# Expert weights loaded over the context's halves and split ahead of the mixture, with a new order of value steps, exponentials and output transposition

## What was changed

- XT_hi and XT_lo become views of a buffer W_mid that outlives cross attention. Experts 6 to 11 are loaded into it as soon as the last pair's value projections are done, while its 17 steps run; experts 12 to 16 are loaded from the start of self attention.
- 12 pieces (experts 6 and 7) are split in the last pair's steps, 7 pieces in the output projection of cross attention, 7 in self attention, and 22 are left for the mixture, one or two to a turn.
- In each pair one value step moves from ahead of the last rough scores to behind the first two true scores, and the transposition of the last pair's output and its copy move from step 1 to step 12.
- In self attention the scale goes into the mask of the queries, and the maximum is negated by the reduction, so one VectorE instruction (nmx from mx) in each of 8 steps is gone. Eight spare matmuls are put between its first steps.

```diff
--- before.py
+++ after.py
@@ -73,8 +73,12 @@
 VALUES = (2, 1, 2, 1, 2, 1, 2, 3)
 EARLY_V = NS - 1
 WEIGHT_STEPS = (4, 7, 10)
-EXPERT_STEPS = (2, 3, 5, 6, 8, 9)
-OUTPUT_STEP = 1
+EXPERT_STEPS = (3, 5, 6, 8, 9, 11)
+OUTPUT_STEP = 12
+
+LAST_STEPS = (4, 5, 6, 7, 8, 9, 11, 12, 13, 14, 15, 16)
+
+OUTPUT_PIECES = ((8, 0), (8, 1), (8, 2), (8, 3), (9, 0), (9, 1), (9, 2))
 
 
 def unit_width(u):
@@ -101,8 +105,9 @@
         O = sb("O", [P, 2, IH, 2 * XDH], F32)
         OT = sb("OT", [P, INNER // P, NLAT], F32)
         Wout = sb("Wout", [P, INNER // P, D], F32)
-        XT_hi = sb("XT_hi", [P, DC, NTOK], F16)
-        XT_lo = sb("XT_lo", [P, DC, NTOK], F16)
+
+        XT = experts.mid[:, :, :, :, :].rearrange("p x w c n -> p (x w c n)").bitcast(F16)
+        XT_hi, XT_lo = (XT[:, i * DC * NTOK:(i + 1) * DC * NTOK].rearrange("p (c n) -> p c n", c=DC) for i in range(2))
         W_raw = sb("Wqkv_raw", [P, DC, 3, P], F32)
         W_hi = sb("Wqkv_hi", [P, 2, DC, 3, P], F16)
         W_lo = sb("Wqkv_lo", [P, 2, DC, 3, P], F16)
@@ -339,6 +344,9 @@
                     experts.load_one(sp, ins, p)
                 elif p == experts.EARLY:
                     experts.load_small(sp, ins)
+            sp.wait_ge(v_proj, PAIRS * NS)
+            for x in range(experts.EARLY, experts.EARLY + experts.MID):
+                experts.load_one(sp, ins, x)
 
         @block.gpsimd
         def _(pool):
@@ -509,21 +517,23 @@
                         for s in range(v, v + VALUES[u - 2]):
                             value_step(s)
                         v += VALUES[u - 2]
-                    for s in range(v, EARLY_V - 1):
+                    for s in range(v, EARLY_V - 2):
                         value_step(s)
                     act.wait_ge(row_sum, p + 1)
                     nc.scalar.copy(QB[64:65, 0, :], psK[0:1, 0, 0:NLAT]).then_inc(row_ready2, 1)
-                    value_step(EARLY_V - 1)
+                    value_step(EARLY_V - 2)
                     for s in range(NS):
                         prob_step(s, s % 2)
-                        if s == 0:
-                            value_step(EARLY_V)
+                        if 1 <= s <= 2:
+                            value_step(EARLY_V - 2 + s)
                         if s == OUTPUT_STEP and p > 0:
                             output_step(p - 1)
                         if p + 1 < PAIRS and s in WEIGHT_STEPS:
                             weight_step(WEIGHT_STEPS.index(s))
                         if 1 <= p <= experts.EARLY and s in EXPERT_STEPS:
                             experts.high(nc, act, p - 1, EXPERT_STEPS.index(s))
+                        if p == PAIRS - 1 and s in LAST_STEPS:
+                            experts.high(nc, act, experts.EARLY + LAST_STEPS.index(s) // 6, LAST_STEPS.index(s) % 6)
                     if p + 1 < PAIRS:
                         start_pair(p + 1)
 
@@ -531,6 +541,8 @@
             main()
 
             nc.scalar.activation(spare[:, 3:4], ident[:, 0:1], ACT.Sqrt)
+            for x, i in OUTPUT_PIECES:
+                experts.high(nc, act, x, i)
             output_step(PAIRS - 1)
 
         @block.vector
@@ -687,8 +699,12 @@
                             weight_step(WEIGHT_STEPS.index(s - 1))
                         if 1 <= p <= experts.EARLY and s - 1 in EXPERT_STEPS:
                             experts.low(nc, dve, p - 1, EXPERT_STEPS.index(s - 1))
+                        if p == PAIRS - 1 and s - 1 in LAST_STEPS:
+                            experts.low(nc, dve, experts.EARLY + LAST_STEPS.index(s - 1) // 6, LAST_STEPS.index(s - 1) % 6)
                     if p + 1 < PAIRS:
                         start_pair(p + 1)
+                    else:
+                        experts.low(nc, dve, experts.EARLY + 1, 5)
 
                     dve.wait_ge(pv, at + NS)
                     nc.vector.tensor_copy(o_sum[:, :, :, :], acc[:, :, :, 0:XDH]).then_inc(sums_copied, 1)
@@ -704,6 +720,8 @@
                                             ALU.mult).then_inc(o_done, 1)
 
             def output():
+                for x, i in OUTPUT_PIECES:
+                    experts.low(nc, dve, x, i)
                 for i in range(IH):
                     dve.wait_ge(o_proj, i + 1)
                     nc.vector.tensor_tensor(xs[:, i, :], psS[:, i, 0:D], xs[:, i, :], ALU.add).then_inc(x_done, 1)
@@ -847,7 +865,7 @@
 
                     def attend_step(s, buf):
 
-                        if s >= EARLY_V:
+                        if s >= EARLY_V - 1:
                             pe.wait_ge(v_lo, at + s + AHEAD)
                         pe.wait_ge(probs, at + s - 1)
                         if s % (CHUNK * 2) == 0:
@@ -867,7 +885,7 @@
                             value_step(s)
                         v += VALUES[u - 2]
                         guess_step(u - 1)
-                    for s in range(v, EARLY_V - 2):
+                    for s in range(v, EARLY_V - 3):
                         value_step(s)
                     guess_step(UNITS - 1)
 
@@ -876,7 +894,7 @@
                     pe.wait_ge(k_copied[0], (p + 1) * COPIED)
                     pe.wait_ge(guess_read, halves_through(p, UNITS - 2))
                     score_part(1, 1, 0)
-                    value_step(EARLY_V - 2)
+                    value_step(EARLY_V - 3)
                     pe.wait_ge(guess_read, halves_through(p, UNITS - 1))
                     score_part(0, 0, 0)
                     pe.wait_ge(top_ready, p + 1)
@@ -888,19 +906,20 @@
                             last = nc.tensor.matmul(psK[0:1, h, i * P:(i + 1) * P], tops[:, u:u + 1], turner[:, :],
                                                     start=True, stop=True)
                     last.then_inc(row_sum, 1)
-                    value_step(EARLY_V - 1)
+                    value_step(EARLY_V - 2)
                     pe.wait_ge(row_ready, p + 1)
                     pe.wait_ge(row_ready2, p + 1)
                     for s in range(2):
                         score_part(s, s, 1).then_inc(scores, 1)
+                    value_step(EARLY_V - 1)
                     value_step(EARLY_V)
-                    if p > 0:
-                        pe.wait_ge(v_hi, at + EARLY_V)
-                        turn_output(p - 1)
-                    pe.wait_ge(v_lo, at + EARLY_V - 1 + AHEAD)
+                    pe.wait_ge(v_lo, at + EARLY_V - 2 + AHEAD)
                     high_step(0, 0)
                     for s in range(2, NS):
                         attend_step(s, s % 2)
+                        if s == OUTPUT_STEP and p > 0:
+                            pe.wait_ge(v_hi, at + EARLY_V)
+                            turn_output(p - 1)
 
                     if p + 1 < PAIRS:
                         start_pair(p + 1)
@@ -943,6 +962,7 @@
 
 
 BUSY_GROUP = 5
+BUSY_STEP = 2
 
 
 BUSY_NORM, BUSY_TURNED, BUSY_SUMS, BUSY_MERGED, BUSY_NORM2, BUSY_TURNED2 = 16, 2, 6, 3, 14, 2
@@ -1023,7 +1043,6 @@
         head_mask = sb("head_mask", [P, HC])
         side_mask = sb("side_mask", [P, SIDES])
         QM = [sb(f"QM_{part}", [P, DC, SIDES, OWN], F16) for part in ("hi", "lo")]
-        mx = sb("mx", [P, STEPS, 2])
         nmx = sb("nmx", [P, STEPS, 2])
         den = sb("den", [P, AH])
         rden = sb("rden", [P, AH])
@@ -1057,7 +1076,6 @@
         v_lo = sem("v_lo")
         xb_ready = sem("xb_ready")
         scores = sem("scores")
-        mx_ready = sem("mx_ready")
         nmx_ready = sem("nmx_ready")
         probs = sem("probs")
         rests = sem("rests")
@@ -1110,9 +1128,12 @@
             nc.scalar.activation(work[1][:, :], work[0][:, :], ACT.Sqrt).then_inc(root_ready, 1)
 
             nc.scalar.activation(a_spare[:, 0:1], ident[:, 0:1], ACT.Exp)
+            experts.high(nc, act, 9, 3)
             for c in range(DC):
                 act.wait_ge(turned, c + 1)
                 nc.scalar.copy(YT[:, c, :], psH[:, c, 0:NLAT]).then_inc(turned_copied, 1)
+            for i in range(2):
+                experts.high(nc, act, 10, i)
             act.wait_ge(weights.loaded, weights.LOADS)
             for u, (w, oc) in enumerate(QK_UNITS):
                 act.wait_ge(qk_proj, u + 1)
@@ -1129,7 +1150,7 @@
                 for i in range(2):
                     cols = slice(i * NLAT, (i + 1) * NLAT)
                     last = nc.scalar.activation(PM[:, g % BUFS, cols], psS[:, g % SBUFS, cols], ACT.Exp,
-                                                bias=nmx[:, g, i:i + 1], scale=A_SCALE,
+                                                bias=nmx[:, g, i:i + 1],
                                                 accum_out=den[:, 2 * g + i:2 * g + i + 1])
                 last.then_inc(probs, 1)
 
@@ -1144,14 +1165,14 @@
                     exp_step(g)
                 if g >= TURN_LAG:
                     copy_step(g - TURN_LAG)
-                if g >= STEPS:
-                    experts.high(nc, act, experts.EARLY, g - STEPS)
+                if STEPS <= g < STEPS + 2:
+                    experts.high(nc, act, 10, 2 + g - STEPS)
 
```

(49 more changed lines are left out.)

## What the kernel has to compute

```python
x = x + xattn(ctx_1024, layernorm(x), ...)   # 16 heads of 64, 4096 context tokens + 256 latents as keys
x = x + attn(layernorm(x), ...)              # 16 heads of 16, circulant projections
x = x + ffn(layernorm(x), ...)               # shared expert + 16 experts, top 4

def _swiglu(x, wg, wd, wu):
    return jax.nn.silu(x @ wg.T) * (x @ wu.T) @ wd.T
...
    for e in range(E):
        routed = routed + g[:, e:e + 1] * _swiglu(x, w1[e], w2[e], w3[e])
    shared = _swiglu(x, sw1, sw2, sw3)
    out = (shared + routed).reshape(B, S, Hd)
```

## The kernel as it stood

| what | before |
|---|---|
| time, median of 3 runs | 605.38 us (604.4 to 683.92) |
| the profiled execution's own time | 605.09 us |
| its span, slowest core | 603.4 us (cores 601.6 to 603.4) |
| mean granted TensorE clock of the cores | 0.974 to 0.983 |
| PE busy | 555.5 us (92%) |
| DVE busy | 484.3 us (80%) |
| ACT busy | 396.0 us (66%) |
| POOL busy | 191.4 us (32%) |

### Its profile

How to read it: one execution, slowest core, us unless ns; L and a number is a source line. 1 busy time by engine, 2 the same in 40 slices (tenths; PEclk the granted TensorE clock), 3 DMA queues, 4 the chain that set the end, 5 groups by cost and what they waited for, 6 DMA issues and landing times. The chain is left out here.

```text
span 603.4 us, 16420 instructions; the slowest of 8 cores (601.6 to 603.4 us)
## 1 busy us (share of the span) xinstructions
PE 555.5 (92%) x6606; PEld 428.1 (71%) x6606; DVE 484.3 (80%) x717; ACT 396.0 (66%) x809; POOL 191.4 (32%) x238
## 2 busy tenths in 40 slices
PE   0479999999999999999999999999999999888786
PEld 0355689569857975896689668857975798565684
DVE  6998878888887987797879787887987774686886
ACT  0686676568667856785677568666866764374774
POOL 5103720461066007402730371056007500150222
PEclk9979999999999999999999999999999999968999
DMA  8934631452155116403541362145005400692000
GB/s 192 267 20 92 141 84 29 104 129 60 32 117 125 47 41 153 125 6 72 136 109 28 79 147 66 28 110 127 6 10 132 98 2 1 204 293 81 2 2 10
DMA packets 48491, 52.87 MB, mean 88 GB/s; under 512 B 7584, under 2 KB 35616, under 8 KB 47904
## 3 DMA queue, kind: packets, MB, share of 16 engines
q1 hardware_dynamic: 48416, 51.83, 35.2%
HBM read 23.36 MB, written 0.13 MB: 39 GB/s over the span
## 5 line engine op out<-in xcount | busy, mean ns | idle before, releaser
L663 DVE TENSOR_TENSOR PL<-PR 128x1024 f16<-128x1024 f32 x136 | 166.4, 1228 | 39.5 <-ACT PR L497 38.6
L650 DVE TENSOR_REDUCE maxes<-psS 128x2 f32<-128x1024 f32 x128 | 150.8, 1219 | 31.6 <-PE psS L809 31.6
L497 ACT ACTIVATE PR<-psS 128x1024 f32<-128x1024 f32 x136 | 139.7, 1027 | 45.8 <-PE psS L821 45.7
L380 POOL TENSOR_TENSOR K_lo<-Kf,K_hi 128x512 f16<-128x512 f32 x56 | 64.6, 1154 | 249.5 <-ACT Kf L463 226.7
L387 POOL TENSOR_TENSOR VP<-Vf,VP 128x256 f16<-128x256 f32 x136 | 92.3, 679 | 44.5 <-ACT VP L490 30.8
L832 PE MATMUL psK<-VP,PR 128*128 128x129 f16 x1088 | 84.6, 220 | 0.2 <-ACT PR L497 0.2
L821 PE MATMUL psS<-QA,KS 128*128 128x256 f16 x544 | 81.9, 273 | 0.9
L821 PE MATMUL psS<-QB,KU 65*128 65x256 f16 x544 | 80.6, 272 | 0.0
L832 PEld LDWEIGHTS psK<-VP,PR 128*128 128x128 bf16 x1088 | 71.5, 98 | 6.4 <-ACT PR L497 1.9
L724 PE MATMUL psV<-Wqkv_hi,XT_hi 128*128 128x128 f16 x544 | 75.0, 219 | 0.7
L724 PE MATMUL psV<-Wqkv_hi,XT_lo 128*128 128x128 f16 x544 | 74.8, 219 | 0.0
(11 more groups left out here) (269 smaller groups left out, 865.5 us busy)
## 6 DMA issues: line engine op xcount, KB each, us to landing
W_late<-in_experts SPq DMA_DIRECT2D x11, 768.0 KB, 12.8
KS<-K_hi SPq DMA_DIRECT2D x64, 128.0 KB, 2.3
KS<-K_lo SPq DMA_DIRECT2D x64, 128.0 KB, 2.4
KU<-K_hi SPq DMA_DIRECT2D x64, 128.0 KB, 2.4
W_early<-in_experts SPq DMA_DIRECT2D x6, 768.0 KB, 5.9
W_early<-in_ctx SPq DMA_DIRECT2D x4, 1024.0 KB, 11.6
Wqkv_raw<-in_L_xattn_Wkv SPq DMA_DIRECT2D x16, 128.0 KB, 3.4
Wqkv_raw<-in_L_xattn_Wq SPq DMA_DIRECT2D x8, 128.0 KB, 2.5
```

The costliest lines, as they stand in the source:

```text
L380: nc.gpsimd.tensor_tensor(K_lo[:, slot, cols], Kf[:, u % 2, 0:unit_width(u)], K_hi[:, slot, cols], ALU.subtract).then_inc(k_lo2, 1)
L497: nc.scalar.activation(PR[:, buf, :], psS[:, buf, :], ACT.Exp, scale=S_SCALE).then_inc(probs, 1)
L650: nc.vector.tensor_reduce(maxes[:, u, 2 * i:2 * i + 2], guesses[:, 2 * i:2 * i + 2, :], AX.X, ALU.max).then_inc(guess_read, 1)
L663: nc.vector.tensor_tensor(PL[:, buf, :], PR[:, buf, :], hi, ALU.subtract).then_inc(rest, 1)
```

## Expected

TensorE was taken to bound the pairs and VectorE the mixture, where TensorE would become the limit. Terms of -5.9 - 2 + 1.8 = -6.1 us gave near 599 us; the likeliest time was 598.5 us, range 593.8 to 603.

## Measured

Change in run time: -1.2%.

The changed kernel takes 597.55 us (median of 4 runs, 596.87 to 598.59) against 605.43 us before: a ratio of 0.9877 with a 95% interval of 0.9865 to 0.9889, or 7.4 us (6.7 to 8.2) less. One of the four runs of the kernel before took 683.92 us in a slower state that the ratio leaves out, so the ratio isn't quite that of the two medians. The profiled execution took 596.87 us with a span of 595.1 us. PE is busy 548.6 us (92%), DVE 479.8 (81%), ACT 396.5 (67%), POOL 197.4 (33%).

What follows compares the result with a forecast made beforehand.

Steps and rivals of the forecast that it cites:

- 5.9 us less in the mixture: Mixture: VectorE's turn falls from 2.56 to 2.0 us, TensorE limits at 2.1; twelve turns give 5.5 us, the last two 0.4.
- 2 us less in self attention: Self attention's loop: VectorE loses 8 instructions of 0.70 us; 2 of 5.6 us counted, with ScalarE nearly as busy.
- 1.8 us given back elsewhere: Losses: last pair 0.5 us, pieces ahead of self attention's projections 0.5 us, new order in the pairs 0.8 us.
- the third: Last pair: 12 pieces mostly fit beside TensorE, with a short wait for expert 6's load, 0.5 us.
- The new order in a pair: Pairs: TensorE has less work while VectorE ends the maxima, costing 0.1 us a pair, 0.8 us in all.
- The way to a slower kernel: Pairs' TensorE gaps 5.4 us, last pair's loads 5 us, mixture gains only 4 us: 612 us; slower by over 2%: 0.03.

## Afterwards

### Why the prediction was right: the mixture left VectorE's split work for TensorE's own pace

The time was forecast at 598.5 us (593.8 to 603), by 5.9 us less in the mixture, 2 us less in self attention and 1.8 us given back elsewhere. It is 597.55 us. In the profiled executions, which differ by 8.2 us, the mixture gave 6.4 us on the slowest core, self attention 3.8 us, and 2.0 us were given back, nearly all of it in the last pair. So the two gains were put too low, and of the loss only the total was right: two of its three terms were put too high and the third four times too low. That these errors left the total near is luck.

**The main cause was named rightly.** The mixture was held by VectorE at 2.56 us an expert, with three pieces of 0.57 us in each of its turns; with 22 pieces left instead of 39, TensorE holds it at 2.00 us. With the pieces of the kernel before made half as wide, so that half of those weights was never split, and nothing else of the change, the kernel took 598.02 us against 604.87, 6.9 us less. With the same done to the changed kernel it took 597.34 us against 597.55, which is no difference. The first shows that the split work was the price, and not the time at which the weights arrive; the second, with a chain that runs on TensorE without a gap, that TensorE is the limit now. Both halve ScalarE's pieces too. That VectorE's were the ones that held the turn is read from the waits of the kernel before: in the 40 us from 560 to 600 us ScalarE stood 8.3 us behind VectorE's pieces, and VectorE 3.9 us behind ScalarE's.

**The size of the mixture's gain was too small.** It was put at 5.9 us and measured 6.4 us on the slowest core and 7.5 us on cores whose clock stayed up (49.94 us before, 42.41 after). The term that was off is TensorE's time per expert: 30.49 busy us shared over 14.5 experts gave 2.1 us. The count of experts was rough (the 414 matmuls recorded in that stretch, at 30 an expert, are about 14, which would make it 2.2 us), and where TensorE starts and stops, its busy time holds the ends of matmuls that a steady run hides: six matmuls of a product down show as 0.81 to 0.83 us after a gap and 0.66 us without one. The chain of the changed kernel shows 1.34 + 0.66 = 2.00 us.

**Self attention: the gain is of the kind that was forecast, for a reason that was half seen.** It was put at 2 us of the 8 x 0.70 us of the dropped instruction, the one that negated the row maxima. The eight steps became 3.25 us shorter (20.41 to 17.16), and the stretch behind them 0.57 us. The forecast took the 0.70 us as work. In fact the instruction needs 0.17 us, and the rest is a wait: in five of the eight steps it lasts 0.95 to 0.97 us and ends together with a GpSimd instruction that was started just before it. With the instruction put back into the changed kernel the steps took 20.48 us, 3.3 us more, and the whole 601.71 us, 4.2 us more; the 0.9 us outside the steps were not divided. That fits what the Trainium skill says in "SBUF — State Buffer", section "Who interferes with whom": VectorE and GpSimd share one pair of ports as an exclusive lock, whichever comes second is blocked to the end of the other, tensor_scalar is among the operations that can take the pair, and tensor_reduce on this chip never does. The trace agrees: 0.97 us for the tensor_scalar beside GpSimd's 1.04, against 0.68 us for the reduction each time.

**The clock: its part was open in the forecast and is settled in part.** Whether the spare matmuls would hold the clock in self attention was left open. In the changed kernel they hold it (0.99 from 536 to 543 us on core 2, 0.50 before). Without them the kernel took 598.98 us, 1.5 us more, as the clock fell on six of eight cores, and the eight steps took 18.2 to 20.0 us there, but 15.6 us on the two cores where it stayed up. So the 17.2 us of the changed kernel need both, the dropped instruction and the clock. The spare matmuls are no guarantee. With the instruction put back they did not keep the clock from falling to 0.50 behind the last maximum, on all eight cores, and in the kernel that splits expert 6 two steps later the clock fell on one core, whose eight steps took 17.5 us. Up to the last maximum the instruction alone set the pace: 13.51 us with it against 11.59 without, both at a clock of 0.99 to 1.00 on the slowest core. What the higher clock would be worth behind that with the instruction in place is not shown.

**The last pair was mis-sized.** Twelve pieces and a short wait for a load were put at 0.5 us. On core 2, the slowest, the pair is 2.01 us longer, and ScalarE waits 2.4 us in it for expert 6. The load takes as it comes: three cores had hardly a wait (57.8 us for the pair, only 0.2 us more than before, so the pieces themselves mostly fit beside TensorE as forecast), another core of the same chip took 59.62, and in three more kernels with the same last pair the slowest core took 61.5 us. A load's typical time was taken for a time that is the slowest of eight. With the split of expert 6 and 7 started two steps later in the pair the kernel took 595.24 us, 2.3 us less, and no core of its profiled execution took over 59.1 us for the pair. Not all of this is the load: on the slowest core of one of those three kernels TensorE stood still for 1.9 us in the pair without a cause that the profile shows, and in the profiled execution of the changed kernel 1.1 us was lost to a dip of the clock in the mixture that the later kernel did not have.

**The rest.** Three pieces ahead of the projections of self attention were forecast to cost 0.5 us and cost nothing (11.23 us to 11.20), as ScalarE and VectorE were idle there. The new order in a pair was put at 0.1 us a pair; it costs 0.09 us (57.10 against 57.01 us from start to start), and the first pair gains 0.16 us on most cores (0.40 on core 2). But with the order alone put back, the kernel took 595.45 us, 2.1 us less. The new order also issues the last pair's loads 0.7 us later, 0.4 us of it by the later start of the pair; the forecast had no term for this. How the 2.1 us divide is not settled; the starts of the pairs give 0.4 us, and the dip of the clock 1.1 us between the two profiled executions.

**The way to a slower kernel did not come.** The forecast gave it 5.4 us for gaps of TensorE in the pairs and 5 us for loads, against only 4 us gained in the mixture, in sum 612 us. The pairs cost 0.09 us each, and the longest wait of ScalarE for expert 6's load was 2.9 us in all traces. 612 us would have been 1.1% slower, so not "just short" of 2%, which is 617.5 us.

### What to carry to other kernels

When work is spread beside a pipelined stage, count each engine's time per turn. The gain ends where the next engine's time begins, here at 2.00 us on TensorE, and a chain that runs without gaps gives that number better than a share of busy time. A load that must be in time for a fixed step should have the slack of the unluckiest core, since the slowest of eight is what is measured: the kernel with two steps more was 2.3 us faster. A tiny instruction that lasts five times its shortest time is a wait in disguise, and letting the instruction ahead of it do its work, as the reduction does here with the negation, is worth more than its size.

### What the runs showed of the hardware that was not expected

In the profiled execution of the changed kernel all four cores of die 0 had a granted clock of 0.81 from about 572 to 578 us, between stretches at 1.00, and die 1 had none. The windows of TensorE from 571 to 578 us (busy, PEclk, DMA share, GB/s), core 3 and core 4:

```profile
571.00:578.00 7.00, 7.00 (x95) 0.84 0.00 0
...
571.00:578.00 7.00, 7.00 (x107) 1.00 0.00 0
```

It costs 0.9 to 1.1 us: the mixture took 43.3 to 43.5 us on die 0 and 42.4 on die 1. No other profiled execution of this study shows it in its mixture. 0.81 is neither of the clock's two usual levels (1.2 and 2.4 GHz). The Trainium skill, "TensorE: Matmul & The Clock Gate", section "Seeing it yourself", tells of a current limit that takes a whole die to 13/16 of the clock, which is 0.81, and holds it while the load lasts. The value and the whole die agree with this trace; that it holds does not. It was over after some 6 us with TensorE still busy without a gap, and the pairs, with TensorE busy for over 98% of the 340 us from 108 to 448 us on all eight cores, show a clock of 1.00.

The clock also goes with the length of the end of self attention before the change: behind the loop, from the copy of its sums to the mixture's statistics, cores 3 to 6 took 4.7 us with a clock of 1.00 from 543 to 550 us, and the others took 5.6 to 6.0 us at 0.58 to 0.66.
